# Weight casts on ScalarE, another bank for the gates' transposes, a new order of TensorE's second window, and output rows a window earlier, in a recurrent and expert layer on 8 cores

### Which function is being tuned?

```python
def _L0_attn_ref(hidden_states, ...):
    xz = jnp.swapaxes(jnp.einsum('bld,ed->ble', hidden_states, in_proj_w), 1, 2)
    x, z = jnp.split(xz, 2, axis=1)
    x = silu(_dwconv_same(x, conv_x_w)); z = silu(_dwconv_same(z, conv_z_w))
    dtr, Bm, Cm = split(einsum('bdl,ed->ble', x, x_proj_w), [64, 80])
    delta = softplus(einsum('blr,dr->bdl', dtr, dt_proj_w) + dt_proj_b)
    # scan over l, 16 states: h = exp(delta * A) * h + (delta * x) * B ; y = h . C
    y = _selective_scan(x, delta, A, Bm, Cm, D)
    return jnp.einsum('bld,ed->ble', swapaxes(concatenate([y, z], 1), 1, 2), out_proj_w)

def _L0_ffn_ref(x, ...):          # 8 experts, the two best of each row, H = 512
    topk_scores, topk_idx = top_k(sigmoid(x @ gate_W) * route_scale, 2)
    gate_full = ...               # normalised scores at the chosen experts
    y = gelu(x @ W1[e] + b1[e]) @ W2[e] + b2[e]
    return sum_e gate_full * y + (gelu(x @ Ws1 + bs1) @ Ws2 + bs2)

xn = _layernorm(x)
x = x + _L0_attn_ref(xn) * silu(_L0_ffn_ref(xn))
```

### What was edited?

Five edits:

- The 80 casts go from GpSimd to ScalarE, two of them at each of four places of a step. GpSimd still issues the loads and the stores, and waits for the cast.
- The gates' transposes ("t") go to bank B3 instead of B1; ScalarE copies them out, in window 3, instead of VectorE.
- In window 1 TensorE does the convolution and the second in_proj ahead of the experts' first product (`pe_w1`); before, `pe_w1` came first.
- For the first eight output pieces, "g" and the second "s" move from window 1 to window 0.
- The layer norm's tile pairs 3 and 4 move from steps -2 and -1 to -4 and -2.

```diff
-LN_AT = {-9: 0, -8: 1, -7: 2, -2: 3, -1: 4}
+LN_AT = {-9: 0, -8: 1, -7: 2, -4: 3, -2: 4}
@@ for p_ in range(16): if p_ < 8:
         a_ = 33 + 3 * p_
-        places = ((a_ - 1, 3), (a_, 1), (a_ + 1, 1), (a_ + 1, 3), (a_ + 2, 1), (a_ + 2, 3), (a_ + 3, 3))
+        places = ((a_ - 1, 3), (a_, 0), (a_ + 1, 0), (a_ + 1, 3), (a_ + 2, 0), (a_ + 2, 3), (a_ + 3, 3))
@@ def pe_post(pe, piece):
             if piece[0] == "t":
-                pe.wait_ge(*at(*last["B1"]))
-                last["B1"] = ("gfe", p)
+                pe.wait_ge(*at(*last["B3"]))
+                last["B3"] = ("gfe", p)
                 for tb in range(2):
-                    op = tr(pe, B1T[:, tb * 128:(tb + 1) * 128],
+                    op = tr(pe, B3T[0:8, tb * 128:(tb + 1) * 128],
@@ def pe_step(pe, s):
                 elif w == 1:
                     if r is not None:
                         pe_ln_transpose(pe, 2 * r)
+                    if jobs:
+                        pe_conv(pe, jobs[0])
+                        pe_in_proj(pe, jobs[1])
+                    if r is not None:
+                        pe_ln_transpose(pe, 2 * r + 1)
                     if m is not None:
                         pe_w1(pe, m)
-                    if jobs:
-                        pe_conv(pe, jobs[0])
-                    if r is not None:
-                        pe_ln_transpose(pe, 2 * r + 1)
-                    if jobs:
-                        pe_in_proj(pe, jobs[1])
@@ ScalarE
+        def act_late(act, s, n):
+            for k in LATE_AT.get(s, ())[2 * n:2 * n + 2]:
+                act.wait_ge(*at("lb%d" % (k % 2), k))
+                if k >= 2:
+                    act.wait_ge(*at("sb%d" % (k % 2), k - 2))
+                act.activation(sb["ys3"][:, (k % 2) * 1024:(k % 2 + 1) * 1024],
+                               sb["wo"][:, (k % 2) * 2048:(k % 2 + 1) * 2048].bitcast(F32), AF.Copy
+                               ).then_inc(*up("cb", k))
+        def act_gates(act, p):
+            act.wait_ge(*at("gT", p))
+            act.wait_ge(*(at("gm", p - 1, 1) if p else at("ms", 1)))
+            act.activation(gft[0:8, :], B3T[0:8, 0:256], AF.Copy).then_inc(*up("gfe", p))
@@ def act_step(act, s):
                 act_xs(act, m, 1)
+            act_late(act, s, 0)
             if s + 1 in LN_AT:
                 act_rstd(act, 2 * LN_AT[s + 1])
...
                 act_ln_transpose(act, 2 * r + 1)
+            act_late(act, s, 1)
             if jobs:
                 act_in_proj(act, jobs[1])
...
                 act_yo(act, m, 0)
+            act_late(act, s, 2)
             if 0 <= s + 1 < NS:
                 act_exps(act, 4 * s + 5)
+            act_late(act, s, 3)
             if m is not None:
                 act_yo(act, m, 1)
+            for piece in POST.get((s, 3), ()):
+                if piece[0] == "t":
+                    act_gates(act, piece[1])
@@ def dve_post(dve, piece):
-            if piece[0] == "t":
-                dve.wait_ge(*at("gT", p))
-                if p:
-                    dve.wait_ge(*at("gm", p - 1, 1))
-                dve.tensor_copy(gft[0:8, :], B1T[:, 0:256]).then_inc(*up("gfe", p))
@@ def gp_late_load(gp, k):
+            if k < 2:
+                gp.wait_ge(*at("b1d", 2))
+                gp.wait_ge(*at("ca", len(EARLY) - 1))
@@ def gp_late(gp, k):
             if k == 0:
-                gp.wait_ge(*at("b1d", 2))
-                gp.wait_ge(*at("ca", len(EARLY) - 1))
                 gp_late_load(gp, 0)
                 gp_late_load(gp, 1)
-            gp.wait_ge(*at("lb%d" % (k % 2), k))
-            if k >= 2:
-                gp.wait_ge(*at("sb%d" % (k % 2), k - 2))
-            out = sb["ys3"][:, (k % 2) * 1024:(k % 2 + 1) * 1024]
-            gp.tensor_copy(out, sb["wo"][:, (k % 2) * 2048:(k % 2 + 1) * 2048].bitcast(F32)
-                           ).then_inc(*up("cb", k))
             gp.wait_ge(*at("cb", k))
-            gp.dma_start(out=late_piece(dr, k), in_=out).then_inc(*up16("sb%d" % (k % 2), k))
+            gp.dma_start(out=late_piece(dr, k), in_=sb["ys3"][:, (k % 2) * 1024:(k % 2 + 1) * 1024]
+                         ).then_inc(*up16("sb%d" % (k % 2), k))
```

More of the change, by code:

```diff
@@ L256, in build_nc @@
         B3T = ps["B3"][:, :].bitcast(BF16)
-        B1T = ps["B1"][0:8, :].bitcast(BF16)
         def gated(p):
@@ L1437, in dve_post @@
             p = piece[1]
-            if piece[0] == "t":
-                dve.wait_ge(*at("gT", p))
-                if p:
-                    dve.wait_ge(*at("gm", p - 1, 1))
-                dve.tensor_copy(gft[0:8, :], B1T[:, 0:256]).then_inc(*up("gfe", p))
-            elif piece[0] == "s":
+            if piece[0] == "s":
                 q = piece[2]
```

### Where does the old version spend its time?

The page is one execution under the profiler, slowest core; times in us unless marked ns, Lnnn a source line. Parts: engine busy times, 40 slices in busy tenths (PEclk is TensorE's granted clock), DMA queues, the critical chain, the costliest instruction groups (busy, mean ns, idle before and its releaser), DMA issues.

```text
span 2688.6 us, 35562 instructions; the slowest of 8 cores (2631.0 to 2688.6 us)
## 1 busy us (share of the span) xinstructions
PE 1774.5 (66%) x10204; PEld 927.6 (35%) x10204; DVE 2090.8 (78%) x1738; ACT 1549.1 (58%) x2353; POOL 1223.1 (45%) x899
## 2 busy tenths in 40 slices
PE   2636454555666677767767787678868886647766
PEld 1323222222333333333333444334434443414444
DVE  5518998978998899988998887678868877676741
ACT  2335463553765678767786666566747767444410
POOL 1023553545345466635533455265545645134361
PEclk9877676777888889978898889788988888868888
DMA  9796686787423644564455465866767658453455
GB/s 278 244 257 199 206 242 193 201 256 237 144 106 117 201 142 142 146 189 147 140 177 177 132 215 186 235 194 204 225 206 236 220 191 260 139 166 94 129 161 149
DMA packets 237799, 502.99 MB, mean 187 GB/s; under 512 B 22832, under 2 KB 130395, under 8 KB 220460
## 3 DMA queue, kind: packets, MB, share of 16 engines
q1 hardware_dynamic: 186076, 282.48, 33.5%
q0 software_dynamic: 50528, 217.91, 27.9%
q10 hardware_dynamic: 1008, 0.34, 0.1%
HBM read 388.77 MB, written 112.49 MB: 186 GB/s over the span
## 4 chain that ended last, share of the span: by engine, by line
PE 30%; DVE 21%; ACT 21%; issue 15%; DMA 10%; SPq 1%; POOL 1%; DVEq 1%; ACTq 1%; POOLq 0%
DVE P L1166 11%; PE PA L602 10%; PE B L602 9%; PE PB L602 9%; ACT dA L924 6%; DMA Cb<-d_bc 2%; ACT L978 2%; DMA wo<-d_wout 2%; ACT L1036 2%; DVE P L1174 2%; ACT xst L1027 2%; ACT yo L1065 1%; ACT L924 1%; ACT zt L978 1%; DMA ov_a<-x 1%
## 5 line engine op out<-in xcount | busy, mean ns | idle before, releaser
L1166 DVE TENSOR_TENSOR_SCAN P<-dA,P 128x2057 bf16<-128x2057 f32 x256 | 1146.0, 4477 | 50.7 <-ACT dA L924 50.1
L924 ACT ACTIVATE dA<-delta,A_neg 128x512 f32<-128x512 f32 x1024 | 653.3, 713 | 14.4 <-DVE P L1166 13.6
L602 PE MATMUL B<-P,ident 128*128 128x512 bf16 x1024 | 309.8, 431 | 136.4 <-DVE P L1174 135.3
L1545 POOL COPY cz<-P 128x8 bf16<-128x8 bf16 x112 | 121.4, 1084 | 602.8 <-DVE P L1166 602.7
L1523 POOL DMA_INDIRECT w<-d_w,widx x92 | 322.2, 3502 | 159.0 <-PE PB L602 83.4
L1155 DVE TENSOR_TENSOR P<-u,Bb 128x2048 bf16<-128x2048 bf16 x256 | 318.5, 1244 | 34.1 <-DMA Bb<-d_bc 34.1
L1174 DVE TENSOR_TENSOR P<-P,Cb 128x2048 bf16<-128x2048 bf16 x256 | 314.5, 1228 | 13.1 <-DMA Cb<-d_bc 13.0
L955 ACT ACTIVATE xzh<-B 128x512 bf16<-128x512 f32 x128 | 75.5, 589 | 410.8 <-PE B L602 410.8
L602 PE MATMUL B<-xnt,win 128*128 128x512 bf16 x960 | 273.6, 435 | 16.9 <-ACT xpr L993 12.9
L1182 DVE SCALAR_TENSOR_TENSOR delta<-B,dtb,spl 128x512 f32<-128x512 f32 x64 | 48.0, 750 | 216.2 <-ACT spl L942 214.8
L602 PEld LDWEIGHTS B<-P,ident 128*128 128x128 bf16 x1024 | 101.9, 107 | 281.1 <-issue 213.7
(11 more groups left out here) (222 smaller groups left out, 3121.6 us busy)
## 6 DMA issues: line engine op xcount, KB each, us to landing
wo<-d_wout SPq DMA_DIRECT2D x33, 1024.0 KB, 6.8
wo<-w_w POOLq DMA_DIRECT2D x64, 512.0 KB, 7.6
win<-d_win SPq DMA_DIRECT2D x120, 256.0 KB, 5.3
d_ys<-yo SPq DMA_DIRECT2D x92, 256.0 KB, 6.4
d_w<-ys POOLq DMA_DIRECT2D x64, 256.0 KB, 6.6
Bb<-d_bc SPq DMA_DIRECT2D x32, 512.0 KB, 9.3
Cb<-d_bc SPq DMA_DIRECT2D x32, 512.0 KB, 15.8
ov_c<-d_yz SPq DMA_DIRECT2D x32, 512.0 KB, 5.4
```

The lines of the kernel that those rows point to most:

```text
L602: return pe.matmul(out, lhsT, rhs, start=first, stop=end, skip_group_check=True)
L924: op = act.activation(sb["dA"][:, (Q % 3) * QW + n * SEG + 2:(Q % 3) * QW + (n + 1) * SEG], sb["delta"][:, (s % 2) * T:(s % 2 + 1) * T], A ...
L1166: dve.tensor_tensor_scan(P, sb["dA"][:, (Q % 3) * QW:(Q % 3) * QW + QN], P, 0.0, ALU.mult, ALU.add).then_inc(*up("sc", Q))
L1545: gp.tensor_copy(view(sb["cz"], Q % 32 * 10 + 1, [[10, 2], [2, 4]]), view(sb["P"], (Q % 4) * QW + SEG, [[QW, 2], [SEG, 4]])).then_inc(*up( ...
```

### What were the times without the change?

| | |
|---|---|
| median of 3 runs | 2686.44 us (2683.33 to 2687.99) |
| the profiled execution's own time, its span | 2690.13 us, 2688.6 us |
| spans of the 8 cores | 2631.0 to 2688.6 us |
| busy: PE, DVE, ACT, POOL | 66%, 78%, 58%, 45% |
| means over the span, DVE: scan L1166, product with B L1155 | 4477 ns, 1244 ns |
| POOL weight casts L1644 | x80, 115.2 us, 1441 ns each |
| POOL weight casts, wait for their load | 107.6 of 128.3 us idle before them |
| DVE wait before `delta` L1182, whole span | 214.8 us on ACT L942 |

### What was expected?

The prediction took VectorE to set the pace, waiting every step for ScalarE's softplus before delta. Its terms, -48 + 10 - 11 - 17 + 5, gave about -61 us, shaded to -56: 2630 us, range 2592 to 2672.

### What happened to the run time?

New time over old: 1.0446, so slower.

The change made the kernel slower: 2803.51 us median of 4 runs (2790.64 to 2829.57) against 2687.22 us before, a ratio of 1.0446 with a 95% interval of 1.0369 to 1.0523. The profiled execution took 2807.68 us; the spans of its cores are 2775.8 to 2806.1 us, and every core of it is longer than any of before.

A forecast was written before the change was run, and what follows sets the result against it.

The forecast's parts named there:

- the mixing ("g") costs nothing in window 0: Output steps: the mixing's 2.1 us leave window 1 for window 0, where TensorE was a little ahead; no cost counted.
- the earlier "s" costs some 10 us in all: Output steps: the second "s" in window 0 delays the experts' transposes and so the softplus; some 10 us lost.
- 80 casts cost 5 us: Casting stretch: ScalarE takes 80 casts of about 1 us into 167.4 us of statistics waits; 5 us lost waiting on loads.
- in_proj's read and a table load leave the chain: Window 1: ScalarE reads in_proj during TensorE's first product, so read and table load before GELU, about 2 us, leave the chain.
- 48 us from the output steps: About 24 steps with output pieces: 2 us gained in each from the new order and the moved mixing, 48 us.
- 11 from the 22 steps between: The 22 steps between: half a microsecond gained in each, 11 us, as VectorE is already about 90% busy there.
- The other bank and the earlier tiles: Gates' transposes in another bank and layer norm tiles set earlier: taken as 0 to 3 us, not in the sum.
- GpSimd's casts slow VectorE: Casting stretch: GpSimd's casts lengthen VectorE's scans and products with B by about 17 us, most of which returns.
- The way out that the prediction named: Slower case, 0.07: load-bound casts delay exponentials 3 us in ten steps, window 0's matmuls cancel window 1's gain; about 2705 us.

### Why was the prediction wrong: three pieces of work were set ahead of what VectorE waits for?

Forecast was 2630 us, 2% faster; measured 2803.51 us, 4.5% slower. The main cause is order, in three places. With the output pieces (the mixing of the experts' rows, "g", and the second quarter of out_proj, "s") alone put back into window 1 the kernel took 2729.94 us and steps 32 to 57 fell from 1018.4 to 928.8 us. With the casts alone put back on GpSimd it took 2761.99 us, and with the old order of window 1 alone in the layer norm steps 2782.78; steps 0 to 9 fell from 571.7 to 511.0 and 550.1 us. With all three back it took 2625.62 us, 0.979 of before: the rest of the change is a gain. (Stretches are medians of the 8 cores.)

1. *The step that failed most: the mixing ("g") costs nothing in window 0, since TensorE was a little ahead there, and the earlier "s" costs some 10 us in all.* TensorE's slack was real, but before the change it lay between the experts' two transposes (TensorE waited 1.57 us there for ScalarE), and the pieces were put ahead of both. And they were priced by their matmuls, not by what they wait for. In one step of the changed kernel the mixing waited 9.64 us for its gathered rows, in another the "s" 4.09 us for its weights; in window 1 these loads had one window more to land. The first transposes, ScalarE's copy of them, the softplus and `delta` all stand behind such a wait: from 1500 to 2300 us ScalarE's waits for these transposes rose from 0.3 to 79.4 us and VectorE's at `delta` from 121.3 to 182.0 us, and the latter fell to 108.4 with the pieces back. The price was 90 us. With only "s" early the stretch took 967.4 us, so 39 us are the eight "s" and 51 us the sixteen "g". Of the waits of the "g" (36 to 68 us in all, by core; 7 to 13 with the pieces back) 5 to 19 us were not for loads but for VectorE to free the pair; and after its wait of 9.64 us the mixing took 3.9 us at a granted clock of 0.50, not the 2.1 us that were counted. No run divides the 90 us between waiting and the matmuls' own time.

   The Trainium skill, page "PSUM — Partial Sum Buffer", section "Engine vs sequencer instructions", calls the queues of ScalarE, VectorE and GpSimd strict FIFO and says that TensorE's matmuls start and complete in program order. By that rule, the trace agrees: the transposes at 2217.95 us started only behind the mixing that had waited until 2214.26.

2. *The next step: ScalarE has 167.4 us of waits in the casting stretch, so 80 casts cost 5 us, for their waits on loads.* The idle time was there, and ScalarE had the capacity: with 83 us more of work (1631.9 against 1549.1 us) it is busy for 58% of the span, as before. But the 167.4 us are one wait in each step (9 of 11 to 27 us), all in the same place, for VectorE's statistics, and only one pair of casts of four stands there. The last pair stood ahead of the second output copy and of the counts, the third ahead of the exponentials too, and both waited there for loads that GpSimd issues only once an earlier cast is done. In one step of the changed kernel these four casts took 4.2 us and waited 4.5 (0.71, 2.30 and 1.53), all of it ahead of the counts, for which VectorE stood 7.01 us. With the old order of window 1 in the layer norm steps, steps 0 to 9 took 550.1 us; with the last pair of casts moved behind the counts as well they took 497.2, 53 us less with ScalarE's work unchanged. The term of 5 us was 61 to 69 (571.7 less 511.0; 550.1 less 481.6).

3. *Not tried on the layer norm steps: "in_proj's read and a table load leave the chain", 2 us in a step.* This was read from a step without layer norm rows; for the layer norm steps the sum had no term. There the first product used to run right behind the first transposes, at 353.89 us in a step of before, while ScalarE waited for VectorE's statistics until 371.37. The new order puts it behind the second transposes, whose bank ScalarE frees only after that wait. It then ran at the end of the chain: in one step TensorE waited 9.79 us, ran the second transposes and the product, ScalarE's table load for GELU waited 5.06 us for it, and the scan behind the exponentials 8.03 us. Cost: 21.6 us with the casts on ScalarE, 29.4 with them on GpSimd (511.0 against 481.6).

4. *In the other steps: 48 us from the output steps (less 10 for the "s") and 11 from the 22 steps between.* With the three edits back, steps 32 to 57 took 922.5 us against 936.7, and here new order and other bank are not separated. Steps 10 to 31 took 676.8 against 683.3, but kernels with the same work there took up to 687.6, so a gain in them is not shown. The wait of 5.6 us at the second in_proj that was taken for the chain went mostly to the next wait: GELU's table load now waits 4.1 us for the first product. One link was shortened and the whole step taken to shorten by it.

5. *The other bank and the earlier tiles: 0 to 3 us.* This term was too small, in the good direction. From step 58 on only the gates' bank, and who copies them out, differs from before; there the kernels took 308.3 to 313.9 us, before 328.2. Before, the product that the softplus reads waited 29.2 us in 4 waits from 2300 us on for VectorE to copy the gates out of its bank B1, and VectorE in turn 24.7 us at `delta` in the last stretch; in the changed kernel both waits are gone. The edit was not run alone.

6. *GpSimd's casts slow VectorE, 17 us.* Right: from 250 to 720 us the scan went from 4665 to 4443 ns and the product with B from 1490 to 1204, and with the casts alone back on GpSimd they were at 4608 and 1572 again. Over 39 and 38 of them the change is 8.7 + 10.9 = 19.5 us. It was outweighed by the waits. The page "SBUF — State Buffer" of the Trainium skill, section "SBUF: two separate sides", says that VectorE and GpSimd share a port pair under an exclusive lock, and that ScalarE does not wait on anyone for its ports; the trace agrees in direction, as the longest scan fell from 5306 to 4536 ns once the casts were on ScalarE.

7. The way out that the prediction named (casts wait for loads and hold the exponentials; window 0's matmuls delay the softplus; 2705 us) is near what happened. But it had 3 us in a step for the casts, where some 6 were lost, mostly at the counts and not at the exponentials; it had only the matmuls' time for the pieces; and it had nothing for the layer norm steps. A chance of 0.07 was too small.

### What carries over to other kernels?

Before work is moved ahead in an in-order engine, ask what it waits for, and not only how long it runs: its wait is handed to all that stands behind it. Slack of the engine does not cover a load that has not landed, and slack behind a result that others wait for does not cover work put in front of it. Idle time of an engine is room only at the place where it is idle. And an order read off one kind of step has to be laid over every other kind that shares it: here one order was read off a step without layer norm rows and cost 22 to 29 us in steps 0 to 9. A bank shared by two jobs is worth looking at in the same way: one product stood up to 8.79 us for a copy that had nothing to do with it.

### What did the runs show of the hardware?

TensorE's clock made the experts' first product dearer where it had come to stand behind a wait. After 9.79 us of waiting it ran with a granted clock of 0.51 of full speed, near the 1.2 GHz level, and 8 matmuls took 1.89 us; the same product before, run between other work, took 1.05 us at 353.89. Windows of 460.0 to 468.5 us of after: busy PE, PEld, DVE, ACT, POOL, then clock, DMA share, GB/s:

```profile
460.00:468.50 8.50, 8.50 (x37) 4.72 (x38) 8.50 (x6) 3.46 (x5) 2.13 (x4) 0.51 0.68 185
```

The four groups of 8 matmuls thus took 7.5 us together instead of 4.2, on the chain that ends at the exponentials. The granted clock of 250 to 700 us was 0.63 with the whole change and 0.73 both before and with the three edits back. How much of the loss is the clock's alone was not measured. The mixing shows the same: 3.9 us at 0.50 (2214.3 to 2218.5 us of after) behind a wait of 9.64 us, 2.1 us at 1.00 (1883.5 to 1885.7 us of before) in the middle of work.

A cast of 128 x 1024 is no shorter on ScalarE by its median: 1056 ns there, 1048 on GpSimd. But on GpSimd single ones took up to 4646 ns, as the one at 381.29 us of before, beside a scan of VectorE that ran from 380.67 us for 4.43; that makes their mean 1441. On ScalarE the longest took 1067.
